# Joining the last head group's outputs to the second batch's chunks on chip

### Which function is being tuned?

```python
Q, K, V = (proj(Wq), proj(Wk), proj(Wv))          # x: (2, 2048, 256), 16 heads of 16
O = flash_attention(Q, K, V, 128, scale)           # causal: acc / maximum(l, 1e-12)
y = einsum('btm,nm->btn', O_as_256_columns, Wo)
x = layernorm(x + y)
s = maximum(max(abs(x), axis=2), 1e-12) / 127      # one scale a token
q = clip(round(x / s), -127, 127)                  # the same for the weights, by column
x = layernorm(x + (q @ q_rhs) * s * rhs_scale)
```

### What does the change do?

All four chunks of the second batch now take the last group's 4 heads from `accS`, so the last group stores nothing to memory, and 12 heads of these chunks are loaded. The sums are taken by token: products with `accS` as the stationary operand give, for each token, 4 sums (128 tokens by 16 columns for a chunk), which are inverted; products of the broadcast inverses with the identity spread them to rows by head again, and one VectorE multiplication a half normalises `accS`. The steps at which the chunks start change with it, and so do the slots of the eighth chunk. The eighth chunk's loaded heads are projected at the last step of the group and just behind it. In the front, the first group's maxima items are held until two chunks after the one that they read, with at most 3 a unit, and half of a wait for constants moves behind the first group.

```diff
-    SLOT = [0, 1, 0, 1, 2, 3, 0, 2]
+    SLOT = [0, 1, 0, 1, 2, 3, 0, 1]
...
-    CHUNK_START = SOON_START + [LAST_GROUP + k for k in (2, 15, 24, 35, 38)]
-    HALF_START = [at for at in SOON_START for s in range(2)] + \
-        [LAST_GROUP + k for k in (2, 5, 15, 17, 24, 26, 35, 37)] + [ALL + 1, ALL + 2]
+    JOINED = range(CHUNKS, ENDS)
+    COPIED = [LAST_GROUP + FIRST[c] + 1 for c in range(1, CHUNKS)] + [ALL - 1]
+    HALF_START = [at for at in SOON_START for s in range(2)] + [LAST_GROUP, LAST_GROUP + 2] + \
+        [at for k in COPIED[:-1] for at in (k + 2, k + 4)] + [ALL + 1, ALL + 2]
...
-    LAST_DUE = dict(steps_of(mean=1, norm=3, mean2=10, norm2=12, gap=0), rstd1=2, to_int=5, turn=6, take=6, product=7, scale=8,
-                    residual2=9, rstd2=11, store=13)
+    JOIN_DUE = dict(LATE_DUE, spread=0, normalise=0, project0=1, project1=1)
+    LAST_DUE = dict(LATE_DUE, spread=0, normalise=0, project0=-2, project1=-2, finish=1)
...
-            while n < AHEAD and seen < sum(ITEM_COLS[:AHEAD]) * share:
+            while n < AHEAD and seen < sum(ITEM_COLS[:AHEAD]) * share and made < 3 \
+                    and ITEMS[n][0] // TPC + STACK_LAG <= m:
...
-                            if k == FIRST[c] + 2:
+                            if k == FIRST[c] + 2 and g < GROUPS - 1:
                                 store_heads(g, c - 1)
...
+                            if m in JOINED and m < ENDS - 1:
+                                pe.wait_ge(e_last, LAST_STEPS * joined(m) + 3 + s)
...
+                        if m in JOINED and m < ENDS - 1:
+                            y = tiled(rows, accS[:, m % 2, at:at + P], wo_last[:, :], False, True)
...
+                def token_sums(m):
+                    if m == JOINED[0]:
+                        pe.wait_ge(e_wo_set, 3)
+                    if m < ENDS - 1:
+                        pe.wait_ge(e_res, 2 * m - 1)
+                    pe.wait_ge(s_accS, CHUNKS * (GROUPS - 1) + m % CHUNKS + 1)
+                    for t in range(TPC):
+                        y = pe.matmul(token_bank(m)[:, t * HG:t * HG + HG], accS[:, m % 2, t * P:t * P + P], spread[:, 0:P:EYE],
+                                      start=True, stop=True)
+                    y.then_inc(e_token, 1)
+
+                def spread_inverses(e):
+                    m, s = divmod(e, 2)
+                    pe.wait_ge(e_last, LAST_STEPS * joined(m) + 2)
+                    if m < ENDS - 1:
+                        pe.wait_ge(e_res, e - 1)
+                    for t in range(TPH):
+                        for j in range(HG):
+                            y = pe.matmul(spread_bank(m, s)[j * EYE:j * EYE + EYE, t * P:t * P + P],
+                                          last_sums[:, s * TPH + t, j:j + 1].broadcast_to([P, EYE]), ident[:, :],
+                                          start=True, stop=True)
+                    y.then_inc(e_spread, 1)
...
-                project_last()
                 for k in range(NS - LAG, NS):
                     values(GROUPS - 1, k)
-                spread_sums()
                 for k in range(ALL, DONE_AT + 1):
-                    end_parts(k)
-                    if 0 <= k - ALL - 1 < 2:
-                        finish_projection(k - ALL - 1)
                     for t in range(TPH):
                         project(k, t)
+                    end_parts(k)
...
-                    at_least(act, s_ost[c % 2], OST * (CHUNKS // 2 * g + c // 2))
+                    if g < GROUPS - 1 or c < 2:
+                        at_least(act, s_ost[c % 2], OST * (CHUNKS // 2 * g + c // 2))
+                    else:
+                        act.wait_ge(e_y, TPH * late(2 * (JOINED[c - 2] + 1)))
...
+                def invert_last(m):
+                    dve.wait_ge(e_token, joined(m) + 1)
+                    rows = last_sums[:, :, :].rearrange("p t j -> p (t j)")
+                    dve.tensor_scalar(rows, token_bank(m), TINY, None, ALU.max).then_inc(e_last, 1)
+                    dve.wait_ge(e_last, LAST_STEPS * joined(m) + 1)
+                    dve.reciprocal(rows, rows).then_inc(e_last, 1)
+
+                def normalise_last(e):
+                    m, s = divmod(e, 2)
                     cols = slice(s * HALF, s * HALF + HALF)
+                    dve.wait_ge(e_spread, 2 * joined(m) + s + 1)
+                    dve.tensor_tensor(accS[:, m % 2, cols], accS[:, m % 2, cols], spread_bank(m, s), ALU.mult)\
+                        .then_inc(e_last, 1)
```

More of the change, by code:

```diff
@@ L109, in build @@
     SOON_START = [NS * (GROUPS // B - 1 + m) + 26 for m in range(SOON)]
-    CHUNK_START = SOON_START + [LAST_GROUP + k for k in (2, 15, 24, 35, 38)]
-    HALF_START = [at for at in SOON_START for s in range(2)] + \
-        [LAST_GROUP + k for k in (2, 5, 15, 17, 24, 26, 35, 37)] + [ALL + 1, ALL + 2]
-    SOON_CHUNK_DUE = dict(sums_in=-17, sums_back=-14, load=-7, outputs=-2)
-    CHUNK_DUE = dict(sums_in=-9, sums_back=-7, load=-6, outputs=-2)
+    JOINED = range(CHUNKS, ENDS)
+    COPIED = [LAST_GROUP + FIRST[c] + 1 for c in range(1, CHUNKS)] + [ALL - 1]
+    HALF_START = [at for at in SOON_START for s in range(2)] + [LAST_GROUP, LAST_GROUP + 2] + \
+        [at for k in COPIED[:-1] for at in (k + 2, k + 4)] + [ALL + 1, ALL + 2]
+    soon_chunk = lambda at: dict(sums_in=at - 17, sums_back=at - 14, load=at - 7, outputs=at - 2)
+    CHUNK_DUE = [soon_chunk(at) for at in SOON_START] + [
+        {part: LAST_GROUP + k for part, k in zip(("sums_in", "sums_back", "load", "outputs"), at)}
+        for at in ((-16, -13, -11, -4), (-14, -11, -6, 1), (-13, -9, 2, 8), (-8, -4, 6, 14), (5, 9, 21, 29))]
     def steps_of(**at):
@@ L129, in build @@
                     take=7, product=8, scale=9, residual2=10, rstd2=12, store=14)
-    LAST_DUE = dict(steps_of(mean=1, norm=3, mean2=10, norm2=12, gap=0), rstd1=2, to_int=5, turn=6, take=6, product=7, scale=8,
-                    residual2=9, rstd2=11, store=13)
-    DUE = [SOON_DUE[e % 2] if e < SOON_HALVES else LATE_DUE if e < 2 * ENDS - 2 else LAST_DUE for e in range(2 * ENDS)]
+    JOIN_DUE = dict(LATE_DUE, spread=0, normalise=0, project0=1, project1=1)
+    LAST_DUE = dict(LATE_DUE, spread=0, normalise=0, project0=-2, project1=-2, finish=1)
+    DUE = [SOON_DUE[e % 2] if e < SOON_HALVES else LATE_DUE if e // 2 not in JOINED else JOIN_DUE if e < 2 * ENDS - 2
+           else LAST_DUE for e in range(2 * ENDS)]
     DONE_AT = max(HALF_START[e] + max(DUE[e].values()) for e in range(2 * ENDS))
@@ L139, in chunks_due, with joins_due @@
     def chunks_due(k, part):
-        return [m for m in range(ENDS) if CHUNK_START[m] + (SOON_CHUNK_DUE if m < SOON else CHUNK_DUE)[part] == k]
+        return [m for m in range(ENDS) if CHUNK_DUE[m][part] == k]
+    def joins_due(k):
+        return [m for m in JOINED if HALF_START[2 * m] - 1 == k]
     soon_due = lambda k, part: [e for e in due(k, part) if e < SOON_HALVES]
@@ L201, in build @@
     FRONT_TURN = XCHUNKS - 2
+    STACK_LAG = 2
     FRONT_QUOTA, n, seen = [], 0, 0
@@ L205, in build @@
         for u in range(UNITS_X):
+            made = 0
             share = max(0, UNITS_X * m + u + 1 - MIX_FROM) / (UNITS_X * XCHUNKS - MIX_FROM)
-            while n < AHEAD and seen < sum(ITEM_COLS[:AHEAD]) * share:
+            while n < AHEAD and seen < sum(ITEM_COLS[:AHEAD]) * share and made < 3 \
+                    and ITEMS[n][0] // TPC + STACK_LAG <= m:
                 seen += ITEM_COLS[n]
-                n += 1
+                n, made = n + 1, made + 1
             FRONT_QUOTA[m].append(n)
@@ L339, in build @@
         wo_last = sb("wo_last", [P, D], F32)
-        inv_last = sb("inv_last", [P, CH], F32)
+        last_sums = sb("last_sums", [P, TPC, HG], F32)
         e_wo = sem("wo_last_in")
         e_wo_set = sem("last_constants")
-        e_spread = sem("sums_spread")
+        e_token = sem("sums_by_token")
+        e_spread = sem("inverses_spread")
         e_last = sem("last_outputs_normalised")
+        groups_under = lambda m: -(-(SLOT[m] - 1) * 3 * W // (TILES * GR))
         nth = lambda m: SLOT[:m + 1].count(SLOT[m])
@@ L347, in build @@
         NSUM = HEADS * CH // P
-        heads_in = lambda m: HEADS - HG * (m == ENDS - 1)
+        heads_in = lambda m: HEADS - HG * (m in JOINED)
         sum_rows = lambda m: heads_in(m) * CH // NSUM
@@ L381, in build @@
         late = lambda e: e - SOON_HALVES
+        LAST_STEPS = 4
+        joined = lambda m: m - JOINED[0]
+        banks_of = lambda m: ps_score if m == ENDS - 1 else ps_max
+        token_bank = lambda m: banks_of(m)[:, 0, 0:TPC * HG]
+        spread_bank = lambda m, s: banks_of(m)[:, s, 0:HALF]
         s_qs = [[sem(f"q_stack{p}_in{c}") for c in range(CHUNKS)] for p in range(2)]
@@ L512, in load @@
                     if SLOT[m] >= 2:
-                        sp.wait_ge(s_vg, CHUNKS * GROUPS)
+                        sp.wait_ge(s_vg, CHUNKS * groups_under(m))
                     at_least(sp, e_out[SLOT[m]], 2 * 16 * (nth(m) - 1))
@@ L530, in sums_in @@
```

(74 more changed lines are left out.)

### What does the profiler show before the change?

How to read it: one execution, slowest core, us unless ns; L and a number is a source line. 1 busy time by engine, 2 the same in 40 slices (tenths; PEclk the granted TensorE clock), 3 DMA queues, 4 the chain that set the end, 5 groups by cost and what they waited for, 6 DMA issues and landing times.

```text
span 1021.1 us, 35494 instructions
## 1 busy us (share of the span) xinstructions
PE 946.6 (93%) x15412; PEld 481.4 (47%) x15412; DVE 809.8 (79%) x1071; ACT 716.5 (70%) x1494; POOL 271.5 (27%) x443
## 2 busy tenths in 40 slices
PE   7899999999999999999999999999999999888871
PEld 5555545544554454445544554455445554333331
DVE  4588878887888788878789998899888899356557
ACT  3434348788778878887778887787787877788601
POOL 4433442102210221021213230233124211334404
PEclk9999989999999999999999999999999999999955
DMA  5556430002210220022302230124012102141401
GB/s 174 162 179 184 152 113 11 8 8 52 64 34 9 62 61 26 9 67 72 80 3 62 62 111 9 49 65 116 14 34 75 50 20 63 33 138 29 129 11 42
DMA packets 71840, 67.38 MB, mean 66 GB/s; under 512 B 15112, under 2 KB 65608, under 8 KB 71684
## 3 DMA queue, kind: packets, MB, share of 16 engines
q1 hardware_dynamic: 71684, 65.10, 22.5%
HBM read 43.25 MB, written 21.35 MB: 63 GB/s over the span
## 4 chain that ended last, share of the span: by engine, by line
PE 72%; DVE 13%; ACT 8%; issue 3%; POOL 2%; DMA 2%; SPq 0%; POOLq 0%; DVEq 0%; ACTq 0%
PE ps_acc L707 20%; PE ps_max L663 18%; PE ps_score L663 18%; DVE block_max L1002 7%; ACT PR L933 7%; PE ps_score L586 4%; PE ps_score L593 2%; PE ps_max L661 2%; PE ps_max L681 1%; PE ps_score L778 1%; ACT accS L923 1%; PE ps_max L778 1%; PE ps_max L828 1%; PE ps_acc L567 1%; DVE end_slots L1113 1%
## 5 line engine op out<-in xcount | busy, mean ns | idle before, releaser
L1002 DVE TENSOR_REDUCE block_max<-ps_max 128x2 f32<-128x1024 f32 (+3 forms) x640 | 654.3, 1059 | 126.4 <-PE ps_max L663 63.9
L933 ACT ACTIVATE PR<-ps_score 128x512 f32<-128x512 f32 (+3 forms) x1280 | 619.7, 541 | 144.2 <-PE ps_score L663 126.5
L663 PE MATMUL ps_score<-QS,KS 99*32 99x512 bf16 (+3 forms) x5120 | 423.9, 351 | 26.5 <-ACT PR L933 21.2
L663 PE MATMUL ps_max<-KS,QS 96*32 96x512 bf16 (+3 forms) x4544 | 330.6, 350 | 6.7 <-DVE block_max L1002 4.3
L707 PE MATMUL ps_acc<-PR,VG 128*32 128x512 f32 (+3 forms) x2560 | 299.8, 534 | 0.0
L663 PEld LDWEIGHTS ps_score<-QS,KS 99*32 99x32 bf16 x5120 | 153.7, 96 | 215.9 <-ACT PR L933 117.4
L663 PEld LDWEIGHTS ps_max<-KS,QS 96*32 96x32 bf16 x4544 | 129.7, 97 | 134.6 <-DVE block_max L1002 60.0
L1243 POOL TENSOR_SCALAR_AFFINE_SELECT PR<-PR 128x512 f32<-128x512 f32 x128 | 81.9, 640 | 286.9 <-ACT PR L933 286.8
L707 PEld LDWEIGHTS ps_acc<-PR,VG 128*32 128x32 f32 x2560 | 82.8, 110 | 31.5 <-issue 1.3
L681 PE MATMUL ps_max<-mask_q,ident_b 128*32 128x64 bf16 (+3 forms) x1808 | 95.8, 200 | 0.0
L1251 POOL CAST max_parts<-neg_max 16x128 bf16<-16x128 f32 (+1 forms) x30 | 8.9, 298 | 200.1 <-ACT neg_max L918 198.5
(11 more groups left out here) (115 smaller groups left out, 548.9 us busy)
## 6 DMA issues: line engine op xcount, KB each, us to landing
QS<-qparts SPq DMA_DIRECT2D x192, 64.0 KB, 2.3
KS<-kparts SPq DMA_DIRECT2D x192, 64.0 KB, 2.4
qparts<-end_slots SPq DMA_DIRECT2D x16, 384.0 KB, 3.8
kparts<-end_slots SPq DMA_DIRECT2D x16, 384.0 KB, 3.1
PR<-in_L_attn_x SPq DMA_DIRECT2D x8, 512.0 KB, 4.5
heads_out<-accS SPq DMA_DIRECT2D x124, 32.0 KB
end_slots<-row_inv SPq DMA_DIRECT2D x10, 256.0 KB
end_slots<-heads_out SPq DMA_DIRECT2D x10, 256.0 KB
```

What stands on the lines that cost most here:

```text
L663: m = pe.matmul(bank[t * QW:t * QW + QW, 0:w], stack[:, t * QW:t * QW + QW], moving, start=True, stop=stop)
L933: act.activation(PR[:, k % 4, j, 0:w], ps_score[:, bank_of(use), 0:w], ACT.Exp, scale=SCALE).then_inc(s_exp, 1)
L1002: dve.tensor_reduce(block_max[:, h * PAIR:h * PAIR + PAIR, i, b], ps_max[:, slot_at:slot_at + PAIR, 0:w], AX.X, ALU.max).then_inc(s_reduce ...
```

### How fast was the old version?

| what | value |
|---|---|
| time, median of 3 (range) | 1017.28 us (1016.72 to 1019.59) |
| time of the profiled execution | 1022.8 us |
| its span | 1021.1 us |
| TensorE matmul, busy | 946.6 us (93%) |
| VectorE, busy | 809.8 us (79%) |
| ScalarE, busy | 716.5 us (70%) |
| GpSimd, busy | 271.5 us (27%) |
| TensorE busy, 970 to 990 us of the span | 12.72 of 20 us, granted clock 0.56 |
| TensorE busy, 990 us to the end | 10.27 us, granted clock 0.55 |

### What was expected?

The last group was taken as bound by TensorE and ScalarE in turn, and by what in-order TensorE waits for. The sum was 1017.3 - 14 - 3 - 4.5 + 4.5, about 1000 us, range 991 to 1010.

### Did it help?

About level: a run takes 0.45% less time than it did.

| what | before | after |
|---|---|---|
| median of 20 runs | 1019.04 us | 1014.70 us |
| profiled execution | 1022.8 us | 1012.61 us |
| span of the profiled execution | 1021.1 us | 1010.9 us |
| TensorE matmul, busy | 946.6 us | 950.8 us |

The ratio is 0.9955, with a 95% interval of 0.9942 to 0.9968: faster by 4.3 us.

A forecast was written before the change was run, and what follows sets the result against it.

The forecast's parts named there:

- The terms of the tail: Three savings at the last group's end: about 14 us to the copy, 3 to the residual, 4 to 5 after it.
- The stall behind the last scores: Last group's end: TensorE's waits for residual and projection vanish, the copy ends near 972 instead of 986.1, about 14 us saved.
- The sums by token: From that copy to the eighth chunk's first residual: 9.4 us falls to an estimated 6 us, 3 saved.
- The tail without the seventh chunk's parts: From the eighth chunk's first residual to the span's end: 25.6 us falls to an estimated 21, 4 to 5 saved.
- The reordering in the front: In the front, the reordering was put at 1 us either way.
- the term for TensorE's added work: Last group: sums, spreading and third product add 3 to 4 us for each of three chunks; 4 to 5 us shows.
- the deduction for idle time: Last group: TensorE waits 11.9 us for exponentials, so only part of the added work shows, 4 to 5 us.
- The strongest way to end slower: Three joins: TensorE waits for late VectorE, exponentials starve some 7 us per chunk, about 1023 us; slower was given 0.04.

### Why was the prediction right or wrong?

The forecast was 1000 us (991 to 1010), faster; 1014.7 us was measured. The direction was right, the size was not. Of the 14.4 us between forecast and result (the sum gave 1000.3), 9.9 lie in one term of the sum, the work added to TensorE; 1.7 come from the median before, 1019.0 us in 20 runs and 1017.3 in the three that the forecast started from; and 3.4 are the difference between the two traces and the medians. The terms of the tail came out 0.6 us better than forecast.

The main cause of the small gain: the joins of the fifth, sixth and seventh chunk add TensorE work to a stretch that TensorE bounds, and this gives back most of what the tail gained. With the work of these three joins left out, and all else as in the change, the kernel took 1001.01 us, 13.7 us less than the change. With the joins kept, but the chunks at their old steps, it took 1016.53 us; with the eighth chunk's part alone, the other chunks going through memory at those same steps, 1006.22 us. So the change's useful part, the eighth chunk's, is worth 13 us by itself, and the joins of the three other chunks lose 10.3 us of them at those steps. Neither the earlier starts of the chunks nor the granted clock made the stretch long: at the old steps, with a clock of 1.00 throughout, it took 109.8 us.

- The stall behind the last scores was said to save 14 us. From the last exponential to the end of the last copy of `accS` it took 17.3 us before (968.8 to 986.1) and 2.9 us after (980.7 to 983.6): 14.4 us. Right in size; but some 4 us of it are the clock, which the forecast didn't price: the eighth chunk's projection took 9.24 us before, behind TensorE's wait of 5.6 us and at a granted clock of 0.50, and its parts take 5.01 us at 1.00 after.
- The sums by token were said to save 3 us between that copy and the eighth chunk's first residual. The gap fell from 9.4 to 7.0 us. Right; 1.9 us of the rest is the second half's projection, which ends at 985.5 us and stands in TensorE's queue ahead of the token sums.
- The tail without the seventh chunk's parts was said to save 4 to 5 us. It went from 25.6 to 20.3 us: 5.3 us. Right. These three terms sum to 21.5 us in the forecast and 22.1 us in the traces.
- The reordering in the front was put at 1 us either way. The kernel before with this reordering alone took 1018.71 us against 1018.87 us. Right.
- The failed step was the term for TensorE's added work, "3 to 4 us for each of three chunks", and then "only part shows: 4 to 5 us". The score stretch (from the copy of `accS` after the last group's start to its last exponential) grew by 14.4 us, from 97.9 to 112.3 us, and TensorE's busy time in it by 17.4 us. Two things were wrong. The work was mis-sized: by the pieces of the chain, a chunk has about 1.0 us of token sums, two times 0.44 to 0.64 us of spreading, and four tiles at 0.70 us more each (1.57 instead of 0.87 us), which is 4.7 to 5.1 us, or 14.5 us for the three, where the forecast had 9 to 12; the part of the eighth chunk's projection in the stretch, 2.0 us, comes on top, and its move there had no price in the sum at all. (The 0.87 us of a tile is not in the row that the forecast names for it, whose 8.3 us for 128 records would be 1.04 us; the chain has it.) And the deduction for idle time was wrong: it hid 5 to 7 us of the work in the forecast, but TensorE's idle time in the stretch fell by 3.0 us only, from 13.7 to 10.6 us. Its 11.9 us of waiting for exponentials were 30 waits of 0.4 us on average, spread over all steps, and a join's products stand in the queue as blocks of 0.6 to 1.6 us. While TensorE is at them no scores are made, and ScalarE's waits for scores rose from 15.5 to 30.6 us (with the work of the three joins left out they were 19.3 us); then TensorE waits for exponentials again as before.

The strongest way to end slower named the same stretch, but by another mechanism: TensorE waiting for a VectorE that is late with the inverses, and the exponentials starved by some 7 us a chunk. TensorE waited for the inverses once, 0.9 us. ScalarE did starve, by 15.1 us more, 5 us a chunk, but because TensorE was busy with the added products.

On price in float: two tiles of the int8 product, 16 matmuls of 256 columns in bf16, take 0.44 us in the chain, and one tile of the projection, 8 matmuls of 256 columns in float, 0.87 us, four times as much for each matmul. The Trainium skill, "FP8 and Floating Point Precision", section TensorE Precision Notes, gives four passes through the array for true FP32; the trace agrees.

### What carries over to other kernels?

Work that is moved to an engine counts nearly in full where that engine's stretch sets the time (14.4 of 17.4 us here), even if the profile shows it idle there: look at how the idle time is cut (many short waits on the partner of a ping-pong gave 3.0 us back here), and look at the partner's waits too. Split a change by what each part does for the end: the chunk that ends last gains from a shortcut, while chunks that end inside the stretch already hid their round trip through memory (with it the kernel took 1006.22 us, with the shortcut for all 1016.53 us at the same steps), and for them the same shortcut is only more work.

### What did the runs show of the hardware?

The granted clock fell inside the stretch, where TensorE's longest wait was 1.1 us with the change. It was 0.66 from 880 to 885 us, just behind the first token sums, and 0.74 from 905 to 910 us, around the second. In the 5 us before, at 1.00, TensorE had been busy for 4.06 and 3.47 us:

```profile
875.00:880.00 5.00, 4.06 (x48) 1.99 (x48) 3.92 (x11) 5.00 (x11) 0.76 (x2) 1.00 0.91 185
880.00:885.00 5.00, 5.00 (x60) 1.85 (x52) 3.93 (x14) 2.78 (x6) 0.93 (x2) 0.66 1.07 220
...
900.00:905.00 5.00, 3.47 (x49) 1.32 (x48) 4.76 (x13) 5.00 (x12) 1.94 (x2) 1.00 0.02 5
905.00:910.00 5.00, 4.82 (x52) 2.58 (x56) 4.83 (x12) 3.66 (x9) 4.33 (x6) 0.74 0.16 52
```

Without the product of `accS` with the rows of Wo it was 0.68, 0.50 and 0.66 near the three token sums. With all products at the old steps it was 1.00 throughout the stretch. Without the joins' work it was 0.51 from 900 to 905 us, with no token sums there, and it stayed at 1.00 from 880 to 885 us, behind the same 4.06 us of busy time; in the kernel before it was 0.71 from 950 to 955 us. So neither the token sums nor the idle time before a fall explains all of these rows. The cause is open; no run isolated it. Such a stretch of 5 us at 0.50 to 0.74 costs at most 1.3 to 2.5 us (an estimate: 5 us times what is missing from 1.00), as much as some of the terms that are being compared.

The products with few columns took as long as the loads of their stationary operands: the token sums, 4 columns each, take 1.0 us for the four tiles of a chunk, with the loads of the 128x128 float operand busy for 0.97 us. And halving the rows of a stationary operand saved nothing here: without the joins' work, a tile's projection with 128 and 64 rows takes 1.00 us, where the two products of 128 rows took 0.87 us before, both at a granted clock of 1.00.

```profile
883.06 1.00 PE ps_max L796 x16
...
889.67 1.00 PE ps_max L796 x16
```

The first fence of this section is from the windows of the change, the second from the chain of waits of the run without the three joins' work.
